# Queries' outputs as three rounded products, with the low part made on VectorE and x staged through DRAM

### Which function is being tuned?

```python
q = jnp.einsum('bnd,dhk->bnhk', x, Wq)
k = jnp.einsum('bnd,dhk->bnhk', x, Wk)
v = jnp.einsum('bnd,dhk->bnhk', x, Wv)
qf = _softmax_kernel_feats(q, proj, True)
kf = _softmax_kernel_feats(k, proj, False)
kv = jnp.einsum('bnhm,bnhd->bhmd', kf, v)
num = jnp.einsum('bnhm,bhmd->bnhd', qf, kv)
den = jnp.einsum('bnhm,bhm->bnh', qf, jnp.sum(kf, axis=1))
attn = num / den[..., None]
attn_out = jnp.einsum('bnhd,hdo->bno', attn, Wo)
out1 = _layernorm(x + attn_out, ln1_g, ln1_b)
h = jax.nn.elu(out1 @ W1 + b1)
ffn_out = h @ W2 + b2
return _layernorm(out1 + ffn_out, ln2_g, ln2_b)
```

### What was edited?

The outputs of the queries are formed as three products of rounded (fp32r) parts: high times high, high times low, low times high. ScalarE's copies of the turned features and of the combined sums now round to the high part; VectorE subtracts it from the PSUM value for the low part (cross_low, combined_low). The output leaves PSUM through a copy on ScalarE and an addition on GpSimd. Scaling of the sums goes from VectorE to ScalarE, the low parts of early weights from VectorE to GpSimd. The exponential goes ahead of the spreading of the combination. The low parts take the place of x in SBUF: the keys' stage stores x to DRAM, the queries' stage passes it through a staging tile for its bias, and the networks' stage loads it.

```diff
@@ keys, sync
+                    sp.dma_start(f.x_dram[n], g.x[:, n * G:(n + 1) * G, :].rearrange("p j d -> p (j d)")).then_inc(x_kept, 16)
@@ queries
-        freed = {"query": squared, "dash": shifted, "kv": kv_ready, "out": kv_out_ready}
+        freed = {"query": squared, "dash": shifted, "kv": kv_ready, "out": kv_low}
@@ sync
+                    sp.wait_ge(x_out, 16 * n)
+                    sp.dma_start(x_stage[:].rearrange("p j d -> p (j d)"), f.x_dram[n]).then_inc(x_in, 16)
+                    sp.wait_ge(x_shifted, n + 1)
+                    sp.dma_start(f.x_dram[n], x_stage[:].rearrange("p j d -> p (j d)")).then_inc(x_out, 16)
@@ gpsimd
-                for n in range(NG):
-                    pool.wait_ge(normed, n + 4)
-                    x = g.x[:, n * G:(n + 1) * G, :]
-                    pool.tensor_tensor(x, x, mod[:, n // 2:n // 2 + 1, SA, :].to_broadcast([P, G, D]), ALU.add)
+                def add_rows(i):
+                    pool.wait_ge(out_copied, i + 1)
+                    if i % G == 0:
+                        pool.wait_ge(h_in[i // G % HQ], 16 * (i // G // HQ + 1))
+                    row = hq[:, i // G % HQ, i % G, :]
+                    pool.tensor_tensor(row, q_out[:, i % 2, :], row, ALU.add).then_inc(finished, 1)
+                def shift_x(n):
+                    pool.wait_ge(x_in, 16 * (n + 1))
+                    pool.tensor_tensor(x_stage[:], x_stage[:], mod[:, n // 2:n // 2 + 1, SA, :].to_broadcast([P, G, D]),
+                                       ALU.add).then_inc(x_shifted, 1)
+                for i in range(NT):
+                    add_rows(i)
+                    if i % G == 0:
+                        shift_x(i // G)
@@ vector
-                def finish(i):
-                    dve.wait_ge(out_done, i + 1)
-                    if i % G == 0:
-                        dve.wait_ge(h_in[i // G % HQ], 16 * (i // G // HQ + 1))
-                    row = hq[:, i // G % HQ, i % G, :]
-                    dve.tensor_tensor(row, out_ps[:, i % 2, 0:D], row, ALU.add).then_inc(finished, 1)
+                def cross_low(i):
+                    dve.wait_ge(crossed_out, i + 1)
+                    if i >= 2:
+                        dve.wait_ge(out_done, i - 1)
+                    dve.tensor_tensor(qnT_lo[:, i % 2], turn_ps[:], qnT[:, i % 2].bitcast(F32), ALU.subtract).then_inc(crossed_low, 1)
+                def combined_low(b):
+                    for half in range(2):
+                        chunks = slice(half * CH // 2, (half + 1) * CH // 2)
+                        dve.wait_ge(kv_out_ready, 2 * b + half + 1)
+                        dve.tensor_tensor(kv_out_lo[b % 2][:, chunks, :], slot(use["out", 2 * b + half]).rearrange("p (c d) -> p c d", c=CH // 2),
+                                          kv_out(b)[:, chunks, :].bitcast(F32), ALU.subtract).then_inc(kv_low, 1)
...
                     if 0 <= s + 1 < NT:
                         normalise(s + 1)
+                    for b in range(B):
+                        if kv_step(b) == s - 1:
+                            combined_low(b)
                     if i < NT:
                         diag(i)
-                    if 0 <= s - 2 < NT:
-                        finish(s - 2)
                     if i < NT:
                         shift(i)
+                    if 0 <= s < NT:
+                        cross_low(s)
@@ scalar
+                def copy_out(i):
+                    act.wait_ge(out_done, i + 1)
+                    if i >= 2:
+                        act.wait_ge(finished, i - 1)
+                    act.activation(q_out[:, i % 2, :], out_ps[:, i % 2, 0:D], ACT.Copy).then_inc(out_copied, 1)
...
-                    if s >= 0:
+                    if 0 <= s < NT:
                         cross(s)
-                    for b in range(B):
-                        if kv_step(b) == s:
-                            spread(b)
+                    if s >= 2:
+                        copy_out(s - 2)
+                    if s >= 0 and s % TB == TB - 4 and s // TB + 1 < B:
+                        scale_sums(s // TB + 1)
                     if i < NT:
                         exp(i)
                     for b in range(B):
                         if kv_step(b) == s:
+                            spread(b)
                             combined(b)
@@ tensor
                 def cross(i):
                     pe.wait_ge(normed, i + 1)
                     if i:
-                        pe.wait_ge(crossed_out, i)
+                        pe.wait_ge(crossed_low, i)
...
                 def outputs(i):
-                    pe.wait_ge(crossed_out, i + 1)
-                    pe.wait_ge(kv_out_ready, 2 * (i // TB) + 2)
+                    pe.wait_ge(crossed_low, i + 1)
+                    pe.wait_ge(kv_low, 2 * (i // TB) + 2)
                     if i >= 2:
-                        pe.wait_ge(finished, i - 1)
+                        pe.wait_ge(out_copied, i - 1)
+                    into, high, low = out_ps[:, i % 2, 0:D], kv_out(i // TB), kv_out_lo[i // TB % 2]
                     for c in range(CH):
-                        last = pe.matmul(out_ps[:, i % 2, 0:D], qnT[:, i % 2, c, :], kv_out(i // TB)[:, c, :], start=(c == 0), stop=(c == CH - 1))
+                        pe.matmul(into, qnT[:, i % 2, c, :], high[:, c, :], start=(c == 0), stop=False)
+                        pe.matmul(into, qnT[:, i % 2, c, :], low[:, c, :], start=False, stop=False)
+                        last = pe.matmul(into, qnT_lo[:, i % 2, c, :], high[:, c, :], start=False, stop=(c == CH - 1))
                     last.then_inc(out_done, 1)
@@ networks, sync and vector
+                for n in range(NG):
+                    sp.dma_start(g.x[:, n * G:(n + 1) * G, :].rearrange("p j d -> p (j d)"), f.x_dram[n]).then_inc(x_in[n], 16)
...
                 def finish(n):
                     dve.wait_ge(out_rstd, n + 1)
+                    dve.wait_ge(x_in[n], 16)
```

More of the change, by code:

```diff
@@ L1453 @@
 SUMS_AT, WV_AT = 77056, 212704
+X_AT, WIDE_AT = 16512, 158976
 ROWS_AT_STEP, WEIGHTS_AT_STEP = NT - 5, NT - 5
@@ L1527, in performer_keys @@
         own, next_in = mk.sem("k_dve"), mk.sem("qw_in")
+        x_kept = mk.sem("k_x_kept")
         hT_out, next_hT_in = [mk.sem("k_hT_out0"), mk.sem("k_hT_out1")], mk.sem("q_first_hT_in")
@@ L1582, in _ @@
                 sp.wait_ge(next_hT_in, 32)
+                sp.wait_ge(x_kept, 16 * NG)
             @block.gpsimd
@@ L1979, in performer_queries @@
         e, prod, squares = f.wide[:, 0, 0:3, :], f.wide[:, 0, 3, :], f.wide[:, 1, 3, :]
-        qnT = f.wide[:, 1, 0:2, :].rearrange("p i (c n) -> p i c n", c=CH)
+        qnT = nc.alloc_sbuf_tensor_at("qnT_hi", [P, 2, CH, P], F32R, offset=WIDE_AT + SLAB // 2 * G)
         kv = f.wide[:, 1, 2, :].rearrange("p (c n) -> p c n", c=CH)
@@ L1987, in performer_queries @@
         slot = lambda u: ring[:, u % 2, :]
-        kv_out = lambda b: f.sums[:, b].rearrange("p k n -> p (k n)").rearrange("p (c d) -> p c d", c=CH)
-        kv_in, ln2_in, ln2_gated = mk.sem("kv_in"), mk.sem("ln2_in"), mk.sem("ln2_gated")
+        at = lambda name, shape, offset, dt: nc.alloc_sbuf_tensor_at(name, shape, dt, offset=X_AT + offset)
+        kv_out_hi = [nc.alloc_sbuf_tensor_at(f"kv_out_hi{b}", [P, CH, D], F32R, offset=SUMS_AT + b * SLAB) for b in range(B)]
+        kv_out = lambda b: kv_out_hi[b]
+        kv_out_lo = [at(f"kv_out_lo{i}", [P, CH, D], i * SLAB, F32R) for i in range(2)]
+        qnT_lo, q_out = at("qnT_lo", [P, 2, CH, P], 2 * SLAB, F32R), at("q_out", [P, 2, D], 3 * SLAB, F32)
+        x_stage = at("x_stage", [P, G, D], 3 * SLAB + 2 * D * 4, F32)
+        x_in, x_shifted, x_out, ln2_gated = mk.sem("q_x_in"), mk.sem("q_x_shifted"), mk.sem("q_x_out"), mk.sem("ln2_gated")
+        kv_in, ln2_in, out_copied = mk.sem("kv_in"), mk.sem("ln2_in"), mk.sem("q_out_copied")
+        crossed_low, kv_low = mk.sem("qnT_low"), mk.sem("kv_out_low")
         h_in, y_out = [mk.sem(f"q_h_in{i}") for i in range(HQ)], f.y_out
@@ L1999, in performer_queries @@
             mk.sem("kv_out_done"), mk.sem("kv_out_ready"))
-        own, gate_in = mk.sem("q_dve"), mk.sem("gate_in")
+        own, gate_in, eps_ready = mk.sem("q_dve"), mk.sem("gate_in"), mk.sem("q_eps_ready")
         nf = f.early
@@ L2046, in _ @@
                             sp.dma_start(nf.rows[:, i], f.y_dram[i * GT:(i + 1) * GT, :].rearrange("(t p) d -> p t d", p=P)).then_inc(rows_in[i], 16)
+                sp.wait_ge(x_out, 16 * NG)
             @block.gpsimd
@@ L2050, in _, with net_weights_low, rows_power @@
                 pool.wait_ge(ln2_in, 16 * 2 * B)
-                for i, s in enumerate((SA, CA)):
-                    pool.wait_ge(normed, i + 2)
+                for s in (SA, CA):
                     pool.tensor_tensor(mod[:, :, s, :], mod[:, :, GA, :], mod[:, :, s, :], ALU.mult).then_inc(ln2_gated, 1)
                 pool.wait_ge(ln2_gated, 1)
-                for n in range(NG):
-                    pool.wait_ge(normed, n + 4)
```

(55 more changed lines are left out.)

### What does the profiler show before the change?

The page is one execution under the profiler, slowest core; times in us unless marked ns, Lnnn a source line. Parts: engine busy times, 40 slices in busy tenths (PEclk is TensorE's granted clock), DMA queues, the critical chain, the costliest instruction groups (busy, mean ns, idle before and its releaser), DMA issues. The chain is left out here.

```text
span 1584.9 us, 23521 instructions
## 1 busy us (share of the span) xinstructions
PE 1460.1 (92%) x8615; PEld 1202.4 (76%) x8615; DVE 1139.6 (72%) x2255; ACT 687.4 (43%) x1288; POOL 555.7 (35%) x571
## 2 busy tenths in 40 slices
PE   8877579999994799999998999999998999989997
PEld 6444468999993566666647888888887989979996
DVE  6577784863105778888647868787876888999995
ACT  1145135555552322222223333333347777767774
POOL 2422055555553122222410210000006555547666
PEclk7888689999997999999999999999999999999999
DMA  6546839999962211111115011111212000000001
GB/s 212 221 148 223 282 101 272 271 292 276 291 187 68 106 67 67 67 67 67 67 53 167 21 52 54 53 54 54 67 55 86 17 25 14 1 1 28 28 14 41
DMA packets 125618, 167.87 MB, mean 106 GB/s; under 512 B 13840, under 2 KB 89656, under 8 KB 124480
## 3 DMA queue, kind: packets, MB, share of 16 engines
q1 hardware_dynamic: 111712, 144.89, 27.2%
q0 software_dynamic: 9216, 12.59, 4.4%
q10 hardware_dynamic: 4576, 8.90, 1.7%
HBM read 124.36 MB, written 41.99 MB: 105 GB/s over the span
## 5 line engine op out<-in xcount | busy, mean ns | idle before, releaser
L2561 POOL TENSOR_TENSOR ff_hid_lo<-ff_hid,ff_hid_hi 128x512 fp32r<-128x512 f32 x128 | 172.6, 1351 | 161.1 <-ACT ff_hid_hi L2476 159.7
L1347 PE MATMUL h_ps<-xT,w 128*128 128x128 f32 x1536 | 203.1, 286 | 1.1 <-ACT xT L1002 1.1
L1347 PEld LDWEIGHTS h_ps<-xT,w 128*128 128x128 f32 x1536 | 190.1, 198 | 9.7 <-issue 9.7
L2813 PE MATMUL ff_down<-ff_w_hi,ff_hid_hi 128*128 128x256 f32 x512 | 146.9, 287 | 7.1 <-POOL ff_hid_lo L2561 4.6
L2814 PE MATMUL ff_down<-ff_w_lo,ff_hid_hi 128*128 128x256 f32 x512 | 145.3, 284 | 0.0
L2815 PE MATMUL ff_down<-ff_w_hi,ff_hid_lo 128*128 128x256 f32 x512 | 145.2, 284 | 0.0
L1461 PE MATMUL k_ring<-w_hi,hT_hi 128*128 128x512 f32 x256 | 118.9, 465 | 10.0 <-DVE hT_lo L1687 3.7
L1903 PE MATMUL k_acc<-wide_rows,hk 128*128 128x512 f32 x256 | 119.6, 599 | 2.5 <-ACT wide_rows L1837 2.5
L1195 DVE TENSOR_TENSOR yT<-yT_ps,b2T 128x256 f32<-128x256 f32 x48 | 20.4, 424 | 134.8 <-PE yT_ps L1361 132.3
L2260 PE MATMUL q_out_ps<-kv_sums,wide_rows 128*128 128x256 f32 x512 | 115.5, 379 | 0.0
L1828 ACT ACTIVATE k_squares<-k_ring 128x1024 f32<-128x1024 f32 x32 | 32.8, 1024 | 180.9 <-PE k_ring L1463 180.9
(11 more groups left out here) (469 smaller groups left out, 3484.3 us busy)
## 6 DMA issues: line engine op xcount, KB each, us to landing
w<-in_L_ffn_W_dram SPq DMA_DIRECT2D x48, 1024.0 KB, 6.0
w<-in_L_ffn_W_dram SPq DMA_DIRECT2D x48, 256.0 KB, 8.0
expert_sum_dram<-f_zero SPq DMA_DIRECT2D x8, 1024.0 KB, 15.5
x<-in_L_attn_x_dram SPq DMA_DIRECT2D x4, 1024.0 KB, 11.1
h_dram<-hg SPq DMA_DIRECT2D x8, 512.0 KB, 3.6
h_dram<-hk SPq DMA_DIRECT2D x8, 512.0 KB, 5.8
hT_dram<-hT_hi SPq DMA_DIRECT2D x8, 512.0 KB, 6.6
hT_dram<-hT_lo SPq DMA_DIRECT2D x8, 512.0 KB, 7.3
```

The costliest lines, as they stand in the source:

```text
L1347: last = pe.matmul(h_ps[:, e % 2, s * KD + c, :], w1[:, ring_slot(e % RING), s, k, c::KD], xT[:, e % 2, k, :], start=(k == 0), stop=(k == ...
L2561: pool.tensor_tensor(hid_lo[:, m % PARTS, :], hid[:, m % WHOLES, :], hid_hi[:, m % PARTS, :].bitcast(F32), ALU.subtract).then_inc(part_low, 1)
L2813: pe.matmul(into, hid_hi[:, m % PARTS, tile], high[:, c, :], start=(c == 0 and j % 2 == 0), stop=False)
```

### How fast was the old version?

| | |
|---|---|
| time, median of 3 | 1589.38 us |
| profiled execution: time, span | 1587.89 us, 1584.9 us |
| mean granted clock of TensorE | 0.957 |
| busy: PE, DVE, ACT, POOL | 1460.1, 1139.6, 687.4, 555.7 us |
| 850 to 1000 us: PE, DVE, ACT, POOL busy, clock | 147.62, 118.26, 50.39, 23.74 us, 1.00 |
| 1000 to 1160 us: the same | 160.00, 125.81, 52.11, 1.98 us, 1.00 |
| first and last q_out_ps matmul | 869.4, 1181.4 us |

### Did it help?

Change in run time: +0.33%.

The kernel became a little slower: 1594.53 us against 1589.36 us (medians of 13 runs each), a ratio of 1.0033 with a 95% interval of 1.0021 to 1.0046. The forecast was 1575.4 us. The profiled execution took 1597.00 us, its span 1595.0 us, with a mean granted clock of 0.949.

A forecast was written before the change was run, and what follows sets the result against it. TensorE was taken to bound the queries' stage, with VectorE just behind. From 1589.4 us, 17.5 saved on the products and 3.5 given back led to 1575.4 us, range 1569 to 1585.

The forecast's parts named there:

- all that is given back: Queries' stage: later slot release at four combinations, 0.5 to 1 us each, and about 1 us at the end; together about 3.5.
- What fp32 and the rounded products cost: TensorE, each queries' tile: 16 fp32 passes go, some 3.43 us; 24 rounded products come, about 2.88 us.
- That the saving is on the path through all 32 tiles: Queries' stage: 0.55 us a tile less on the path, 17.5 us in all; a plain tile of 9.25 us.
- That VectorE keeps up, at 9.0 us a tile: Queries' tile: 8.18 us without waits, minus final addition 0.41, plus subtraction about 1.22, gives 9.0; TensorE stays just ahead as bound.
- That GpSimd's additions are short beside a tile and so cost nothing: Queries' stage: ScalarE's and GpSimd's added copies and additions are short beside a tile; no cost was given.
- the way to the other side: Queries' stage: VectorE slowed by or waiting for GpSimd becomes the bound, about 10 us a tile, about 1597 us; slower 0.07.
- That x through DRAM rides on idle queues: Keys', queries' and networks' stages: the 4 MB of x stored, passed and reloaded ride on idle queues; no cost was given.

The follow-up runs named there:

- the products alone: Against the kernel after the change: GpSimd's row and bias additions and VectorE's low-part subtractions for features and combined sums left out; 1576.64 us, 0.9913 of before.

### Why the prediction failed

The main cause: the products saved nearly what was forecast, and the rest of the change cost more than that, most of it through VectorE, which was left 0.2 us of slack in a tile, and through GpSimd's passes that stretch VectorE's. With the outputs in fp32 again and all the rest of the change kept, the queries' stage was 15.0 us longer (368.92 against 353.91) and the kernel took 1607.67 us. By these profiles the rest of the change costs this stage 20.9 us against the kernel before, and 20.9 - 15.0 are the 5.9 us by which the stage grew. The forecast had put all that is given back at 3.5 us. With the three suppliers of the products left out (GpSimd's additions, and VectorE's subtractions that make the low parts of the features and of the combined sums) the stage was 13.7 us shorter than after the change, and the kernel took 1576.64 us, 0.9913 of the time before. Of the 7.2 us that remain, 5.1 stand in one step, that of the first combination. That kernel came near the forecast time, but with parts of the work missing.

**What fp32 and the rounded products cost.** The forecast was 3.43 and 2.88 us a tile, 0.55 less, and plain tiles of 9.25 instead of 9.80 us. Measured: 9.18 us after the change, and 9.23 with the suppliers left out. Right.

**That the saving is on the path through all 32 tiles.** Right where TensorE was full: in tiles 8 to 24 the products alone gained 9.0 us. In tiles 0 to 8 it was so only in part: before, four of the eight steps took 8.88 to 9.21 us already, close to the 8.89 us of VectorE's passes without the final addition (7.77) and its wait for the exponential (1.12). With the suppliers left out, the seven steps beside the first combination's gained 2.8 us, where 3.9 would be seven times 0.55; the seven steps of tiles 24 to 31 gained 2.3. The forecast took 9.80 us as the step of every tile, from one tile in the middle.

**That VectorE keeps up, at 9.0 us a tile.** Its busy sum was right, and the subtraction did cover the wait for the exponential. The step that failed is the use of that sum: 0.2 us of slack is a mean, and where a tile was disturbed by more, TensorE waited for the low part of the features: 9.1 us in all, 7.1 of them ahead of the last three turnings. Leaving out the features' subtraction shortened the stage by 6.4 us (0.6 of it by a higher clock in one step) and brought the time to 1586.94 us, although no plain step got shorter by more than 0.1 us.

**That GpSimd's additions are short beside a tile and so cost nothing.** This failed most clearly. An addition of 16 columns took 2.07 us instead of 0.18 and a pass over 1024 columns 3.45 instead of 1.22 us, each begun while GpSimd ran; in sum 12.3 us, of which 10.7 beside its additions and 1.6 beside a subtraction for early weights that also moved to GpSimd. Without the additions the stage was 8.7 us shorter and the kernel took 1585.52 us. The Trainium skill (GPSIMD Engine Reference, "Specifications") names the case: GpSimd contends with VectorE instructions that have two SBUF inputs. The trace agrees: both lines that were stretched read two tiles in SBUF. The prediction had named this as the way to the other side, with a chance of 0.07, and priced it at about 10 us for each tile and 1597 us in all. That this lies near the measured 1594.53 us is luck: most tiles stayed at 9.2 us, a few took 11, and the first combination and the end did the rest.

**What is given back at the combinations and at the end, 3.5 us.** Mis-sized. At the end GpSimd's bias pass over x met the last normalisation, and the stretch after it went from 14.03 to 18.58 us; without GpSimd's additions it was 14.07. At the first combination TensorE waited 4.46 instead of 2.38 us, since the spreading now stood behind the exponential, and the 16 passes behind that wait took 6.7 instead of 3.7 us with the clock at 0.53: that step went from 12.96 to 18.04 us, where the forecast had 0.5 to 1 us. Putting the exponential back behind the spreading brought the wait to 2.38 us and the clock to 1.00, but took only 2.3 us off the step, since a wait of 2.5 us for the sums' low part took the place, and the stage did not get shorter (354.30 us). Leaving out the subtraction for the sums took 2.5 us off the stage, but 1.5 of that stand in this step and needed a higher clock (0.69) behind the same wait, and the time of 1593.27 us can't be told from that after the change.

**That x through DRAM rides on idle queues.** The stages that store and load it kept their lengths within 0.7 us. The indirect cost is that its bias pass on GpSimd is no longer released by VectorE's normalisation. Three of the eight now start when a transfer lands and five right behind an addition of the row, and so they fall at other points of VectorE's step. That the moment of release is the cause, and not the number of passes, was read from the two traces and not tried alone.

What stays open: the shares of the 20.9 us do not add up singly (8.7, 6.4 and 2.5 us apart, 13.7 together). Of the remaining 7.2 us the first combination (5.1) and the start (0.8, where the sums are now scaled on ScalarE) are seen in the traces. No run undid the start, and none put the exponential back with the suppliers left out; that the step would then fall to its old length is not shown. Why the passes behind the same wait ran at 0.53 in some kernels and at about 0.7 in two others is open too.

### What carries over to other kernels?

When work is moved off the bound engine, list what the new work takes from the engine next in line, tile by tile, and ask for slack larger than the longest single disturbance, not only for a smaller sum. Before giving GpSimd additions beside a busy VectorE, mark which VectorE instructions read two SBUF tensors and release GpSimd from one after which none follows for as long as its pass takes, as the kernel before did without one stretched pass (in the new kernel this wasn't tried). Check the steps at both ends of the loop apart from those of the middle: here one reordered wait in the first batch cost 5.1 us, and the end of the loop 4.6 us.

### What did the runs show of the hardware?

- VectorE's passes with two SBUF tensors that began while a GpSimd addition ran waited it out: a 0.18 us addition ended 0.03 us after GpSimd's, a 1.22 us pass 1.08 us after it. Passes with an operand in PSUM did not change in length (a subtraction from PSUM that lay wholly beside a GpSimd pass took 1.21 us).
- GpSimd waits as well: one addition of 256 columns, begun during such a pass of VectorE, took 1.72 us instead of 0.73.
- After a wait of 4.46 us TensorE ran at a granted clock of 0.53 for 6.4 us, and after a wait of 2.38 us at 1.00, in the kernel before and again with the exponential put back. The 2.1 us more of waiting so cost 5.1 us. Behind the same wait in two other kernels, each with one of VectorE's subtractions left out, the clock was 0.71 and 0.69.
